# Zeros of w1 on VectorE, four slots of broadcast ids, half lookups between the first four Gram halves

**Trace summary.** How to read it: one execution, slowest core, us unless ns; L and a number is a source line. 1 busy time by engine, 2 the same in 40 slices (tenths; PEclk the granted TensorE clock), 3 DMA queues, 4 the chain that set the end, 5 groups by cost and what they waited for, 6 DMA issues and landing times.

```text
span 379.8 us, 12565 instructions
## 1 busy us (share of the span) xinstructions
PE 326.6 (86%) x5388; PEld 259.1 (68%) x5388; DVE 222.1 (58%) x364; ACT 187.0 (49%) x321; POOL 271.5 (71%) x291
## 2 busy tenths in 40 slices
PE   0697597788999999798999999998999989849887
PEld 0475475566787778586886778686777778538676
DVE  4798699178484929199293938488384902121240
ACT  1488673264343854356333864375344854453322
POOL 7778777777777777777777777777777777777410
PEclk9999989969999999899999999999999999977999
DMA  6999836225322542334422542254422412322200
GB/s 167 249 205 241 212 93 153 77 70 154 81 76 67 132 114 66 80 85 125 113 69 75 128 110 68 77 123 100 101 74 69 104 52 69 78 73 57 57 24 5
DMA packets 32537, 38.66 MB, mean 102 GB/s; under 512 B 9790, under 2 KB 26387, under 8 KB 32481
## 3 DMA queue, kind: packets, MB, share of 16 engines
q0 software_dynamic: 9056, 18.42, 19.4%
q10 hardware_dynamic: 14148, 10.03, 11.6%
q1 hardware_dynamic: 9277, 9.39, 9.7%
HBM read 34.71 MB, written 0.01 MB: 91 GB/s over the span
## 4 chain that ended last, share of the span: by engine, by line
PE 47%; POOL 13%; DVE 11%; issue 9%; DMA 9%; ACT 7%; SPq 2%; ACTq 1%; POOLq 0%; DVEq 0%
PE looked_ps L399 15%; POOL rows L362 13%; PE mlp_ps L457 11%; PE gram_ps L425 10%; DVE onehot L540 9%; PE mlp_ps L485 6%; PE turned L411 5%; DMA ids_wide<-ids_looked 4%; DMA gram<-tbl 3%; ACT onehot L667 3%; PE mlp_ps L495 2%; SPq L330 2%; ACT onehot L670 2%; ACT gram L262 1%; DVE embT L272 1%
## 5 line engine op out<-in xcount | busy, mean ns | idle before, releaser
L362 POOL DMA_INDIRECT rows<-tbl,ids_now x280 | 267.8, 956 | 85.7 <-issue 82.6
L399 PE MATMUL looked_ps<-onehot,parts 125*128 125x512 f32 x544 | 147.3, 419 | 25.7 <-DVE parts L559 16.2
L540 DVE TENSOR_SCALAR onehot<-ids_wide,row_number 128x513 fp32r<-128x513 int32 x240 | 161.7, 737 | 10.0 <-DMA ids_wide<-ids_looked 9.5
L399 PEld LDWEIGHTS looked_ps<-onehot,parts 125*128 125x128 f32 x544 | 103.0, 198 | 53.3 <-issue 15.1
L272 DVE COPY embT<-turned 128x256 f32<-128x256 f32 (+2 forms) x84 | 48.6, 587 | 127.8 <-PE turned L411 127.8
L262 ACT COPY gram<-gram_ps 27x432 f32<-27x432 f32 x124 | 63.3, 510 | 66.9 <-PE gram_ps L425 57.5
L425 PE MATMUL gram_ps<-embT 128*27 128x27 f32 x4096 | 60.0, 196 | 18.1 <-issue 12.5
L425 PEld LDWEIGHTS gram_ps<-embT 128*27 128x27 f32 x4096 | 48.8, 107 | 35.2 <-issue 29.5
L411 PE MATMUL turned<-identity,rows 128*128 128x128 f32 x280 | 48.4, 284 | 7.0 <-DMA rows<-tbl,ids_now 6.3
L457 PE MATMUL mlp_ps<-z,w 126*128 126x256 f32 (+1 forms) x204 | 47.1, 369 | 0.0
L411 PEld LDWEIGHTS turned<-identity,rows 128*128 128x128 f32 x280 | 34.8, 143 | 17.6 <-DMA rows<-tbl,ids_now 8.3
(11 more groups left out here) (33 smaller groups left out, 80.7 us busy)
## 6 DMA issues: line engine op xcount, KB each, us to landing
ids_wide<-ids_looked ACTq DMA_DIRECT2D x32, 256.5 KB
rows<-tbl,ids_now POOLq DMA_INDIRECT x280
gram<-tbl SPq DMA_DIRECT2D x4, 448.0 KB
bottom<-bottomT SPq DMA_DIRECT2D x8, 128.0 KB
gram<-tbl ACTq DMA_DIRECT2D x2, 448.0 KB
embT<-tbl SPq DMA_DIRECT2D x2, 448.0 KB
z<-gram SPq DMA_DIRECT2D x16, 39.0 KB
z<-gram SPq DMA_DIRECT2D x15, 34.5 KB
```

The costliest lines, as they stand in the source:

```text
L362: pool.indirect_dma_start(rows[p][:, ROW[f], :], None, tables[f - 1], bass.IndirectOffsetOnAxis(ap=ids_now[:, slot, f - 1:f], axis=0),).th ...
L399: mm = pe.matmul(looked_ps[number % 2][:], parts[0:VROWS, n, part, HALF_CHUNKS * half + c, :], onehot[built(q, n, half) % BUILT][0:VROWS, ...
L540: ins = dve.tensor_scalar(onehot[h % BUILT][:, c, :], ids_wide[:, number % WIDE_SLOTS, :, 0:RUN], row_number[:, k:k + 1], None, ALU.is_equal)
```

**Starting point.**

| what | before |
| --- | --- |
| median of 3 runs | 382.35 us (382.03 to 386.68) |
| profiled execution: its own time | 381.69 us |
| profiled execution: span on the core | 379.8 us |
| busy: PE, DVE, ACT, POOL | 326.6, 222.1, 187.0, 271.5 us |
| indirect gathers on POOL (L362) | 280, mean 956 ns, 267.8 us busy |
| from 0 to 40 us: PE busy | 24.04 us |
| from 100 to 300 us: PE busy | 189.05 us |
| from 300 to 340 us: PE busy | 31.68 us |

**Reference program.**

```python
e = jnp.stack([tbl_0[ids[:, 0]], ..., tbl_25[ids[:, 25]]], axis=1)        # 2048 x 26 x 128
all_emb = jnp.concatenate([r_bottom_output[:, None, :], e], axis=1)       # 2048 x 27 x 128
gram = jnp.einsum('bfd,bgd->bfg', all_emb, all_emb)
z = gram[:, _TRIU_I, _TRIU_J]                                             # 2048 x 351
h = jnp.concatenate([z, r_bottom_output], axis=1)                         # 2048 x 479
h = jnp.maximum(h @ W_top1 + b_top1, 0.0)                                 # 512
h = jnp.maximum(h @ W_top2 + b_top2, 0.0)                                 # 256
y = h @ W_top3                                                            # 1
```

**Patch.** The zeros of `w1` are written by VectorE behind its first copy, no longer by GpSimd ahead of its first gather. `ids_wide` has four slots in place of three, so one load more is issued by SyncE at the start and each later one a lookup earlier. In the first lookup phase the third and fourth half lookups stand behind the third and the fourth Gram half, where those two Gram halves had no half lookup between them.

```diff
-WIDE_SLOTS = 3
+WIDE_SLOTS = 4
...
-            pool.memset(w1[:, 0:CHUNKS, :], 0.0).then_inc(w1_zero, 1)
...
                     for h in range(HALVES):
                         grams(i - 1, 0, h, True)
                         look_up(q, *halves[h])
-                for m in range(max(len(halves), NG)):
+                ahead = HALVES if first else 0
+                for m in range(max(len(halves) - ahead, NG)):
                     if k == 0 and m < HALVES:
                         grams(i - 1, 1, m)
-                    if m < len(halves) and not (first and m < HALVES):
-                        look_up(q, *halves[m])
+                    if m + ahead < len(halves):
+                        look_up(q, *halves[m + ahead])
                     if k != 0 and m < HALVES:
                         grams(i - 1, 1, m)
                     if m < NG:
...
             dve.wait_ge(numbers_made, 1)
             dve.tensor_copy(row_number[:], row_number_i[:]).then_inc(numbers_ready, 1)
+            dve.memset(w1[:, 0:CHUNKS, :], 0.0).then_inc(w1_zero, 1)
             dve.wait_ge(numbers_ready, 1)
```

**Effect.** Change in run time: +3.3%.

| what | before | changed |
| --- | --- | --- |
| median | 382.15 us (380.53 to 386.68, 6 runs) | 395.67 us (390.72 to 400.53, 6 runs) |
| profiled execution: its own time | 381.69 us | 397.40 us |
| profiled execution: span on the core | 379.8 us | 395.6 us |
| busy: PE, DVE, ACT, POOL | 326.6, 222.1, 187.0, 271.5 us | 332.6, 222.1, 186.9, 268.2 us |

The changed kernel is slower by 3.3%: the ratio is 1.033, with a 95% interval of 1.026 to 1.040. Executions over 1.5% above the fastest of their kernel are left out of the ratio: one of the kernel before (386.68 us) and two of the changed one (397.40 us, the profiled one, and 400.53).

What follows compares the result with a forecast made beforehand. The prediction took GpSimd's queue of gathers to bound the kernel from end to end. With TensorE's gain hidden, only 0.7 us of memset counted: 382.35 - 0.7 = 381.65 us, predicted as 381.7 us, between 380.4 and 383.2.

Steps and rivals of the forecast that it cites:

- TensorE may gain up to 10 us by 100 us: Start of TensorE: earlier broadcast ids and Gram halves no longer back to back gain up to 10 us, hidden behind gathers.
- The part of the sentence on the ids: Start of TensorE: a load of broadcast ids, 12.00 us of the chain at 29.51 us, is issued earlier.
- a gain of TensorE is hidden: Whole kernel: GpSimd never really waits, so TensorE only waits for gathers sooner; handover in the chain at 289.1 us.
- The way to the other side: Crowded start: a fourth ids load delays the tables, TensorE falls back 3 us, gathers and end slip to about 385 us.
- with almost no slack: GpSimd's queue: 10 gaps ending with a TensorE transpose, 0.3 us each, read as transposes releasing GpSimd barely in time.
- Taking 1.37 us of memset off GpSimd: Ahead of GpSimd's first gather: half of the memset counted as gain, 0.7 us, since the gather also waits for ids.
- That it costs VectorE nothing: Start of VectorE: the memset falls into its 3.25 us wait for the first broadcast ids, costing about nothing.

**Why the prediction was wrong.**

**The main cause.** The new order on TensorE took the overlap from a pipeline with VectorE that it shares. In the first lookup phase VectorE builds a half of a one-hot (2.70 us) behind its copy of a transposed group, and TensorE issued that transpose three half lookups ahead of the one that uses the build. Two of the three were used up when TensorE's half lookups moved two places forward and VectorE's program stayed as it was. Each engine then waited for the other in turn. TensorE waited 14.6 us for one-hots between 74 and 114 us, where the kernel before waited 2.2 us from 62 to 98, and the first dense layer started at 113.81 us for 97.43. The kernel took 395.67 us for 382.15. The order put alone into the kernel before cost at least as much (397.91 us against 381.62). With VectorE's builds moved the same two places, and all of the change kept, the kernel took 380.76 us.

**What the loss is made of.** From the first Gram half to the first dense layer it was 36.1 us before (61.36 to 97.43) and 54.7 us changed (59.13 to 113.81), 18.6 more. The waits for one-hots are 12.4 of it (14.6 - 2.2). The seven half lookups behind the first took 23.75 us in place of 16.24, another 7.5, and other work gave back about 1.3. The 7.5 us are TensorE's clock: over 59 to 114 us the mean granted clock was 0.76 of 2.4 GHz, where it was 0.91 over the same phase before, a mix of the two levels, 1.2 and 2.4 GHz. Of the 7.5 us, 6.2 belong to four half lookups right behind idle stretches of 3.2 to 3.4 us: they took 3.50 to 3.78 us, and with those stretches filled by matmuls of no use they took 2.13 to 2.15 us. The other 1.3 us are the second and the third half lookup, which stand behind Gram matmuls and not behind such a wait. The Trainium skill's page "TensorE: Matmul & The Clock Gate", section "HAM oscillation — how this bites in real kernels", describes the same for a kernel whose TensorE waits for data between bursts: the array falls back to its slow clock and each burst starts slow. The trace agrees, with 3.50 to 3.78 us for 2.12 behind each wait of over 3 us, which is one for VectorE in the place of one for a DMA.

**The step that failed: "TensorE may gain up to 10 us by 100 us".** The prediction looked at what the fourth slot of ids and the half lookups between Gram halves take away from TensorE's waits, and never asked what VectorE had to have done before a half lookup could move forward. TensorE was to be up to 10 us early; it was 16.4 us late at the first dense layer. The part of the sentence on the ids was right in its sign: with the order left as before and the other two parts in place, that layer began at 95.52 us, 1.9 us early and not 10. One load being earlier only uncovered the next. The build of a one-hot that had waited 2.91 us for its ids before, until 41.53 us, ran 6 us earlier in the changed kernel with no wait. The build after it waited 3.82 us for its own ids and began at 43.00 us for 45.29, so 2.3 us of gain were left.

**Where it went after that.** The prediction said that GpSimd's gathers bound the kernel from end to end, so that a gain of TensorE is hidden. For gains this held in the main: with TensorE's order put back its first dense layer was 1.9 us early and the span 378.3 us, and with VectorE's builds moved along it was 3.9 us early and the span 378.8 us, 1.5 and 1.0 less than the 379.8 before. The last gather started 0.4 and 0.9 us earlier in them. For losses it doesn't hold, as TensorE was itself within a few microseconds of being the bound: from 300 us on it waited 3.7 us for gathered rows in the kernel before, and in the changed one it had no such wait. The lateness was carried all the way. TensorE was 16.5 us behind in the third dense layer of the first pair of tiles (130.13 us for 113.67), 17.6 us behind in that of the sixth (341.94 for 324.36), and the span grew by 15.8 us (395.6 - 379.8). That TensorE may lose a little for nothing is seen where its half lookups moved one place and not two: there it was 2.8 us behind at this sixth layer (327.12 for 324.36), and the span was 378.9 us.

**The way to the other side was named with the wrong mechanism.** It was to be a slow start by DMA that puts TensorE 3 us behind, for about 385 us, with GpSimd slipping along because transposes release it "with almost no slack". That slack was misread. The trace of the kernel before had ten gaps of 0.3 us that end with a transpose, and 0.3 us is the gap that issue alone leaves, so such a gap shows no wait. With TensorE 16 us later, the changed kernel had 23 such gaps, of which one was long (2.0 us), and its last gather started at 355.34 us where it had been 355.40. The end slipped by TensorE's own work, and GpSimd sat waiting for it.

**The memset.** Taking 1.37 us of memset off GpSimd was counted as 0.7 us. The first gather started at 3.38 us for 3.52, a gain of 0.14 us, as it then waited 1.81 us for its ids. That it costs VectorE nothing held: it lay from 2.04 to 3.38 us, ahead of a wait of 3.04 us for ids, which landed 0.26 us later than before (6.42 us for 6.16).

The two programs show that TensorE and VectorE would wait by turns before any run, though not what it costs. The Trainium skill's page "Perfetto Trace Analysis", section "Optimization Strategy", asks for each gap which semaphore is waited on and which instruction raises it. Asked here of the half lookup to be moved, the answer is a build on VectorE that stands behind a copy, behind a transpose that the same move puts back. The waits in the trace agree: one-hot for TensorE, transpose for VectorE, in turns.

**What to carry to other kernels.**

When work moves forward in one engine's program, follow each wait of the moved work through the other engines: if the producer stands behind something that the move pushes back, the two run by turns, and the number of steps by which they may drift apart is what counts (here one step cost nothing that the times show, and two cost 3.3 to 4.5%). Ask of an engine that seems to follow the bottleneck how late it may be, for a gain can be hidden where a loss is not. A gap that is as long as every other gap is no sign that slack is short.

**What the runs showed of the hardware.**

The granted clock fell not only in idle stretches. In the kernel before, the half lookup at 80.76 us took 3.51 us with no wait ahead of it; what came ahead were some 9 us of Gram matmuls of 27 columns with gaps of 0.2 to 0.5 us. This is not fixed: in the changed kernel the third half lookup behind such a stretch took 3.67 us, with the idle stretches filled the same one took 2.12 us, and with the order alone changed 2.12 us. Dense 128x128 matmuls in the idle stretches, twelve of them (24 records) in 2.84 us, kept the half lookups behind them at 2.13 to 2.15 us, where those behind the empty stretches took 3.50 to 3.78 us.
